# Second attention: the products with the values on two 64 column halves of the array

### What is the reference?

```python
k = x @ Wk
v = x @ Wv
q = jnp.einsum('btc,qcd->bqtd', x, Wq)
wei = jnp.einsum('bqtd,bsd->bqts', q, k) * scale
wei = jnp.where(causal, wei, -jnp.inf)
wei = jax.nn.softmax(wei, axis=-1)
out = jnp.einsum('bqts,bsd->btqd', wei, v)
out = out.reshape(b, t, -1)
return out @ Wp + bp
```

### What was edited?

The query tiles of a head are put into two groups, (0, 3, 4, 7) and (1, 2, 5, 6), laid side by side in `q_rows`. A chunk is one key tile with those query tiles of one group that may see it: 15 chunks a head, with as many columns in all as before. `v1` has 64 columns (32 values, 32 ones). Group 0 writes partitions 0 to 63 of the bank, group 1 partitions 64 to 127, so a head fills one bank, and the two banks go to heads in turn. The products of a head are issued in three batches (`WEIGH_AT`: after chunks 5 and 9, and after chunk 1 of the next head), alternating between the groups; each group has five `prob` buffers. ScalarE makes one copy a head into `stage`, and four transfers bring it to `att` and `sums`. The small transfers into `q_rows` move from GpSimd's queue to SyncE's, the gathers and the residual are spread differently over the heads, and all four pieces of the second half's normalisation now come after the last head.

```diff
-        v1 = sb("v1", [P, NT, P])
-        prob = [sb(f"prob{n}", [P, BANK]) for n in range(3)]
+        v1 = sb("v1", [P, NT, 2 * HD])
+        prob = [[sb(f"prob{side}{n}", [P, BANK]) for n in range(RING)] for side in range(2)]
+        stage = [sb(f"stage{n}", [P, BANK]) for n in range(2)]
...
-        chunks = [(half, t) for half in range(HALVES) for t in range(PER * (half + 1))]
+        tiles_of = ((0, 3, 4, 7), (1, 2, 5, 6))
+        TILE = tiles_of[0] + tiles_of[1]
+        PLACE = [TILE.index(i) for i in range(NT)]
+        chunks = [(side, t) for t in range(NT) for side in range(2) if t <= max(tiles_of[side])]
         NCH = len(chunks)
-
-        TILES_AT = {1: (0, 1), 2: (2, 3), 3: (4, 5), 4: (6,), 5: (7,)}
+        PER_SIDE = [sum(side == n for side, _ in chunks) for n in range(2)]
+
+        def first_column(side, t):
+
+            return sum(i < t for i in tiles_of[side]) * P
+
+        WEIGH_AT = {5: (0, (0, 1)), 9: (0, (2, 3)), 1: (1, (4, 5, 6, 7))}
+
+        TILES_AT = {1: (0, 1), 2: (2,), 3: (3,), 4: (4, 5), 5: (6,), 6: (7,)}
+        GATHER_AT = {0: (0, 1), 1: (2,), 2: (3,), 3: (4, 5), 4: (6,), 5: (7,)}
         NORMALISE_AT = 6
 
-        SCORES_AT = {0: (0, 1, 2), 1: (3, 4), 2: (5,), 3: (6,), 4: (7,)}
-        MAX_AT = 6
+        SCORES_AT = {0: (0, 1), 1: (2,), 2: (3,), 3: (4,), 5: (5,), 6: (6,), 7: (7,)}
+        MAX_AT = 8
...
+            def unstage(b, h):
+
+                wait_alone(sp, o_used, PRIMED + HEADS * b + h + 1)
+                rows = slice(h % PER * HD, (h % PER + 1) * HD)
+                for side in range(2):
+                    cols = slice(side * BANK, (side + 1) * BANK)
+                    for r, dst in enumerate((att, sums), 2 * side):
+                        sp.dma_start(dst[rows, h // PER, cols], stage[h % 2][r * HD:(r + 1) * HD, :]).then_inc(att_in[h % 2], 16)
...
-            def weigh(b, h, c):
+            def weigh(b, h, rows):
 
                 n = HEADS * b + h
-                half, t = chunks[c]
-                if t == 0 and h == 0:
-
-                    pe.wait_ge(z_done, PRIMED + NT * b)
-                if t == 0 and h:
-                    pe.wait_ge(o_used, PRIMED + HALVES * (n - 1) + half + 1)
-                pe.wait_ge(ex, PRIMED + NCH * n + c + 1)
-                off = max(0, t - PER * half) * P
-                nc.tensor.matmul(O[half][:, off:], v1[:, t, :], prob[c % 3][:, off:], start=(t == 0), stop=True,
-                                 skip_group_check=(t > 0)).then_inc(pv_ps, 1)
+                if rows[0] == 0:
+                    if h < 2:
+                        pe.wait_ge(z_done, PRIMED + NT * b)
+                    else:
+                        pe.wait_ge(o_used, PRIMED + n - 1)
+                for t in rows:
+                    for side in range(2):
+                        if (side, t) not in chunks:
+                            continue
+                        pe.wait_ge(ex, PRIMED + NCH * n + chunks.index((side, t)) + 1)
+                        off = first_column(side, t)
+                        nc.tensor.matmul(O[h % 2][2 * HD * side:2 * HD * (side + 1), off:], v1[:, t, :],
+                                         prob[side][(PER_SIDE[side] * h + t) % RING][:, off:], start=(t == 0), stop=True,
+                                         skip_group_check=(t > 0)).then_inc(pv_ps[side], 1)
...
-                    scores_T(b, h, 0)
                     for c in range(NCH):
-                        if c + 1 < NCH:
-                            scores_T(b, h, c + 1)
+                        scores_T(b, h, c)
                         if h + 1 < HEADS:
                             for i in SCORES_AT.get(c, ()):
                                 scores(b, h + 1, i)
...
-                        weigh(b, h, c)
+                        if c in WEIGH_AT and h >= WEIGH_AT[c][0]:
+                            weigh(b, h - WEIGH_AT[c][0], WEIGH_AT[c][1])
+                weigh(b, HEADS - 1, WEIGH_AT[1][1])
+
...
-            def copy_out(b, h, half):
-
-                act.wait_ge(pv_ps, PRIMED + NCH * (HEADS * b + h) + PER + half * (NCH - PER))
-                rows = slice(h % PER * HD, (h % PER + 1) * HD)
-                cols = slice(half * BANK, (half + 1) * BANK)
-                if h == 0 and half == 0:
-
-                    act.wait_ge(pr_ps, PRIMED + NT * b)
-                nc.scalar.activation(att[rows, h // PER, cols], O[half][:HD, :], ACT.Copy)
-                nc.scalar.activation(sums[rows, h // PER, cols], O[half][HD:2 * HD, :], ACT.Copy).then_inc(o_used, 1)
+            def copy_out(b, h):
+
+                for side in range(2):
+                    act.wait_ge(pv_ps[side], PRIMED + PER_SIDE[side] * (HEADS * b + h + 1))
+                act.wait_ge(att_in[h % 2], PRIMED + 64 * (HEADS // 2 * b + h // 2))
+                nc.scalar.activation(stage[h % 2][:], O[h % 2][:], ACT.Copy).then_inc(o_used, 1)
...
                 if earlier:
-                    normalise(b - 1, 1, 2)
+                    normalise(b - 1, 1, 0)
```

More of the change, by code:

```diff
@@ L1302, in heads_phase @@
     CHECK = ffn_weights.shape[1] // (batches * HEADS)
+    RING = 5
     SCALE = float(D) ** -0.5
@@ L1371, in heads_phase @@
         q_in = [sem(f"q_in{n}") for n in range(QB)]
+        att_in = [sem(f"att_in{n}") for n in range(2)]
+        pv_ps = [sem(f"pv_ps{side}") for side in range(2)]
         check_in = [sem(f"check_in{n}") for n in range(2)]
@@ L1429, in store, with stack, max_in @@
                 sp.dma_start(tokens(x3_out, b), out_row[:]).then_inc(x3_st, 16)
+            def stack(b, h, earlier=True):
+                if h >= QB:
+                    wait_alone(sp, st_ps, PRIMED + NCH * (HEADS * b + h - QB + 1))
+                elif earlier:
+                    wait_alone(sp, st_ps, PRIMED + NCH * (HEADS * (b - 1) + QB * (HEADS_IN[h] - 1) + h + 1))
+                rows = slice(h % PER * HD, (h % PER + 1) * HD)
+                for r, part in enumerate((q4_hi, q4_hi, q4_lo)):
+                    sp.dma_start(q_rows[h % QB][r * HD:(r + 1) * HD, :].bitcast(F32),
+                                 part[rows, h // PER, :].bitcast(F32)).then_inc(q_in[h % QB], 16)
+            def max_in(b, h):
+                n = HEADS * b + h
+                for r, (row, ready) in enumerate(((nmT_hi, nm_hi), (nmT_lo, nm_lo))):
+                    wait_alone(sp, ready, PRIMED + n + 1)
+                    sp.dma_start(q_rows[h % QB][3 * HD + r:3 * HD + r + 1, :].rearrange("o (t q) -> o t q", q=P).bitcast(F32),
+                                 row[:].bitcast(F32)).then_inc(nm_in[h % QB], 16)
+            def unstage(b, h):
+                wait_alone(sp, o_used, PRIMED + HEADS * b + h + 1)
+                rows = slice(h % PER * HD, (h % PER + 1) * HD)
+                for side in range(2):
+                    cols = slice(side * BANK, (side + 1) * BANK)
+                    for r, dst in enumerate((att, sums), 2 * side):
+                        sp.dma_start(dst[rows, h // PER, cols], stage[h % 2][r * HD:(r + 1) * HD, :]).then_inc(att_in[h % 2], 16)
             def sequence(b, earlier, more):
+                if not earlier:
+                    sp.wait_ge(q_lo, PRIMED + 1)
+                    stack(b, 0, False)
+                    stack(b, 1, False)
                 if more:
@@ L1434, in sequence @@
                     sp.dma_start(x1[:], tokens(x1_in, b + 1)).then_inc(x1_ld, 16)
+                max_in(b, 0)
                 for h in range(HEADS):
@@ L1440, in sequence @@
                     sp.dma_start(checked[:, h % 2], ffn_weights[:, bass.ds(n * CHECK, CHECK)]).then_inc(check_in[h % 2], 16)
+                    if h + 2 < HEADS:
+                        if h + 2 == PER:
+                            wait_alone(sp, q_lo, PRIMED + KD * b + 2)
+                        stack(b, h + 2, earlier)
+                    if h:
+                        unstage(b, h - 1)
                     if earlier and h == 3:
                         store(b - 1)
+                    if h + 1 < HEADS:
+                        max_in(b, h + 1)
+                    elif more:
+                        wait_alone(sp, q_lo, PRIMED + KD * (b + 1) + 1)
+                        stack(b + 1, 0)
+                if more:
+                    stack(b + 1, 1)
+                unstage(b, HEADS - 1)
             each_sequence(sp, sequence)
@@ L1446, in _, with gather @@
             sp.wait_ge(x3_st, PRIMED + 16 * batches)
+            for n in range(QB):
+                sp.wait_ge(nm_in[n], 32 * of_head(batches - 1, HEADS - QB + (n - HEADS) % QB))
         @block.gpsimd
         def _(pool):
[L1450 to L1455, removed]
+            def gather(t, c):
+                pool.indirect_dma_start(out=y[c][:, t, :], out_offset=None, in_=results,
+                                        in_offset=bass.IndirectOffsetOnAxis(ap=rows_now[c][:, t:t + 1], axis=0)
+                                        ).then_inc(y_in[t], 16)
@@ L1457, in _ @@
             pool.wait_ge(rows_ready, PRIMED + 1)
```

(104 more changed lines are left out.)

16 lines of the change are left out of this document (5 added, 11 removed).

### Where does the old version spend its time?

The page is one execution under the profiler, slowest core; times in us unless marked ns, Lnnn a source line. Parts: engine busy times, 40 slices in busy tenths (PEclk is TensorE's granted clock), DMA queues, the critical chain, the costliest instruction groups (busy, mean ns, idle before and its releaser), DMA issues. The chain is left out here.

```text
span 2260.9 us, 32665 instructions
## 1 busy us (share of the span) xinstructions
PE 1931.5 (85%) x10598; PEld 1543.1 (68%) x10599; DVE 1276.3 (56%) x2884; ACT 711.2 (31%) x1302; POOL 427.3 (19%) x404
## 2 busy tenths in 40 slices
PE   5988718888888992997997998984999999999996
PEld 4877618888888992555555555543778788788785
DVE  2566526666666566577676677563355355355353
ACT  2332202222222321453552553544222122122121
POOL 0033342222222003412312302101011011011010
PEclk9989859999999996999998999996999999999998
DMA  4112232222222113212321311205200000000000
GB/s 149 57 68 81 69 114 94 74 75 74 74 77 77 40 43 120 76 44 62 88 60 37 95 32 41 73 7 173 74 19 10 10 19 10 9 19 10 10 10 11
DMA packets 75538, 129.13 MB, mean 57 GB/s; under 512 B 9265, under 2 KB 58673, under 8 KB 73777
## 3 DMA queue, kind: packets, MB, share of 16 engines
q1 hardware_dynamic: 51040, 70.76, 9.7%
q0 software_dynamic: 14336, 47.50, 7.1%
q10 hardware_dynamic: 10064, 9.70, 1.2%
HBM read 80.49 MB, written 34.60 MB: 51 GB/s over the span
## 5 line engine op out<-in xcount | busy, mean ns | idle before, releaser
L1591 PE MATMUL mO<-mprob,mv 128*128 128x512 f32 (+3 forms) x768 | 333.3, 523 | 4.5 <-ACT mprob L1718 4.3
L1718 ACT ACTIVATE mprob<-mST 128x512 f32<-128x512 f32 (+3 forms) x384 | 183.3, 490 | 302.7 <-PE mST L1576 214.2
L1248 ACT ACTIVATE eh<-epsH,ebias 128x256 f32<-128x256 f32 x288 | 136.8, 475 | 407.0 <-PE epsH L1212 352.7
L192 PE MATMUL fmm<-fha,fh 128*128 128x512 f32 x1024 | 244.6, 398 | 12.1 <-ACT fh L287 6.6
L1853 DVE TENSOR_REDUCE mnmax<-mS 128x1 f32<-128x128 f32 (+7 forms) x256 | 188.0, 756 | 108.2 <-PE mS L1554 107.7
L192 PE MATMUL fmm<-fhb,fh 128*128 128x512 f32 x1024 | 242.0, 396 | 1.7 <-ACT fh L287 1.7
L1573 PE MATMUL mST<-mq_rows,mk_rows 128*128 128x512 f32 (+3 forms) x384 | 239.9, 635 | 3.0 <-DMA mq_rows<-mnmT_lo 3.0
L192 PEld LDWEIGHTS fmm<-fha,fh 128*128 128x128 f32 x1024 | 192.2, 189 | 64.5 <-ACT fh L287 7.1
L192 PEld LDWEIGHTS fmm<-fhb,fh 128*128 128x128 f32 x1024 | 191.5, 188 | 48.3 <-ACT fh L287 2.2
L327 ACT ACTIVATE fg<-fmm,fscl 128x512 f32<-128x512 f32 x128 | 88.0, 688 | 385.2 <-PE fmm L192 385.2
L277 POOL TENSOR_TENSOR fha<-fg,fha 128x512 fp32r<-128x512 f32 x64 | 82.5, 1290 | 603.9 <-ACT fha L297 603.9
(11 more groups left out here) (277 smaller groups left out, 4092.9 us busy)
## 6 DMA issues: line engine op xcount, KB each, us to landing
first_expert<-expert_weights_dram POOLq DMA_DIRECT2D x8, 2048.0 KB, 8.0
mchecked<-ffn_weights_dram SPq DMA_DIRECT2D x32, 352.0 KB, 3.0
fstaged<-ffn_weights_dram SPq DMA_DIRECT2D x20, 512.0 KB, 3.9
ex<-slots_dram SPq DMA_DIRECT2D x37, 256.0 KB, 2.6
results_dram<-ey ACTq DMA_DIRECT2D x37, 256.0 KB, 2.1
mq_rows<-mq_hi POOLq DMA_DIRECT2D x64, 128.0 KB, 2.6
axs<-xT_dram SPq DMA_DIRECT2D x4, 1024.0 KB, 7.1
axin<-x_dram SPq DMA_DIRECT2D x4, 1024.0 KB, 6.2
```

Of the source, the lines that this page charges most:

```text
L192: last = nc.tensor.matmul(ps, w, rhs[q][:, k, :], start=(k == 0 and q == 0), stop=(k == K - 1 and q == parts - 1))
L1248: nc.scalar.activation(h[:, m % 4], psH[m % 4][:], ACT.Relu, bias=bias[:, b, m:m + 1]).then_inc(h_act, 1)
L1591: nc.tensor.matmul(O[half][:, off:], v1[:, t, :], prob[c % 3][:, off:], start=(t == 0), stop=True, skip_group_check=(t > 0)).then_inc(pv_p ...
L1718: nc.scalar.activation(prob[c % 3][:, off:], ST[c % 2][:, off:], ACT.Exp).then_inc(ex, 1)
```

### How fast was the old version?

| | before |
|---|---|
| median of 3 runs | 2265.51 us (2261.78 to 2266.82) |
| profiled execution, its time | 2262.59 us |
| its span in the profile | 2260.9 us |
| TensorE matmul busy | 1931.5 us, 85% |
| VectorE busy | 1276.3 us, 56% |
| ScalarE busy | 711.2 us, 31% |

### What happened to the run time?

New time over old: 1.0381, so slower.

The kernel became slower: 2352.73 us (2348.04 to 2353.42) against 2266.16 us (2261.78 to 2267.24) of the kernel before, a ratio of 1.0381 with a 95% interval of 1.0362 to 1.0401. The profiled execution has a span of 2346.3 us, 85.4 us more than before.

What follows compares the result with a forecast made beforehand. The prediction took TensorE to set the pace in the second attention, 14.96 us a head. From 2265.5 us it took 96 us off for the heads and added 20 us for boundaries and end: 2190 us, range 2140 to 2278 us.

Steps and rivals of the forecast that it cites:

- products of 64 columns run at the same time on the two halves of the array: Second attention, products with the values: both halves stream at once, so 333.3 us could fall to about half, ceiling 167 us.
- The rival that the prediction named for a slower kernel: Second attention: halves do not stream together, products keep 10.4 us, chunks and boundary add; about 2300 us, slower 0.17.
- 0.6 us a chunk: Second attention, score banks: a 512 column chunk takes 1.22 us, so two banks give some 0.6 us a chunk.
- the 20 us of boundary: Two normalisation pieces moved out of the last head: about 4 us at three boundaries, 7 us at the end, 20 us.
- 3 us less in each head: Second attention: a head falls from 14.96 us to about 12 us, 96 us over 32 heads.
- The products cost 10.4 us a head and fall by some 5 us: Second attention, TensorE's products with the values: 10.4 us a head could halve, some 5 us less, not all coming out.
- 15 chunks at 0.6 us, batches partly hidden behind exponentials, 12 us a head: Second attention: 15 chunks take 9 us, three product bursts about 4 us partly overlap exponentials; about 12 us a head.
- must fit into the first nine chunks: Second attention: VectorE's maxima, 188.0 us or 5.9 us a head, must fit into a head's first nine chunks.
- Nothing on the clock: Second attention: the forecast's sum has no term for TensorE's granted clock.

### Why was the prediction wrong?

The prediction was 2190 us, faster; the kernel took 2352.7 us. Its idea that products of 64 columns run at the same time on the two halves of the array holds: two products of 512 columns, one in each half, took 1.08 us together, and one alone in one half 1.07 us. The rival that the prediction named for a slower kernel, halves that do not stream together, is not what happened. (At the prediction's own 0.6 us a chunk, three more chunks in 32 heads and the 20 us of boundary would have made 2343 us, and not the 2300 us that it gave. That this lies near the measured time is chance.)

**The main cause** is the order that came with it. The forecast wanted 3 us less in each head; the 22 intervals inside the sequences took 40 us more in all. The products are issued in three long batches a head, and TensorE, which runs in order, issues no scores meanwhile. VectorE and ScalarE run dry behind each batch, and TensorE then waits for them: 1.35 us for the maxima and about 1 us for exponentials in a head at full clock. That takes back what the products save: such a head takes 15.0 us, against 14.96 us before. And in 16 of the 22 intervals these waits bring the granted clock to its lower level, 1.2 GHz, for a part of the head, which then takes 16.4 us and more. With the waits filled by matmuls that nobody reads, the clock stayed at 1.00 and 29 of the 40 us were gone. With seven small batches a head instead of three and nothing else changed, the clock stayed at 1.00 in 20 of the 22 intervals, a head took 14.1 us and the kernel 2302.8 us (one run), 50 us less than the change. That is more than the 40 us lost inside the sequences. Even so the intervals inside the sequences were only 8 us under the kernel before, where 3 us a head would have made 66 us, and the kernel stayed 37 us slower than the kernel before: the intervals at the boundaries were as long as in the change, 41 us over the kernel before. Of these 41 us a part stays open (last point below).

Step by step:

- *The products cost 10.4 us a head and fall by some 5 us.* Mis-sized. The 10.4 us were the busy time of a group whose instructions overlap with the next ones. In a step of the kernel before that holds one transposed chunk and one product of 512 columns, 1.08 us pass from the start of one chunk to the start of the next. Single instructions of 512 columns start 0.23 us apart in the same trace (those for the next queries), which leaves some 0.85 us for the product; 4608 columns a head are nine of these, 7.7 us. After, the three batches take 4.74 us. So the saving was about 3.0 us, an estimate from these rows.
- *15 chunks at 0.6 us, batches partly hidden behind exponentials, 12 us a head.* This is the step that failed. A head took 15.0 us at full clock. The 0.6 us was, if anything, too much: it was read from a chunk of 512 columns, and 15 chunks share 4608 columns, 307 on average. But the batches were not hidden: ScalarE was idle 1.3 to 2.0 us at each. The maxima, which "must fit into the first nine chunks", did not fit, since two batches lie in that stretch. Issuing the next head's scores earlier took the wait for the maxima away (43.2 to 5.6 us in all) but added to the wait for exponentials (32.4 to 43.8 us), and gained only 10 us: the waits are coupled, and only the small batches shortened both (to 17.1 and 8.9 us). The price of going back from 64 to 128 columns was left out too. In the kernel before with the stationary values narrowed to 64 columns and nothing else changed, it was 0.23 us a product; three batches a head would make some 0.7 us, an estimate from that.
- *Nothing on the clock.* The prediction put the clock at nothing, though its new waits would make TensorE idle more often than in the dense heads at 1.00. In the change the clock fell in 16 of the 22 intervals inside the sequences. With the waits filled by matmuls that nobody reads it stayed at 1.00, and these intervals took 28.8 us less in all, with more work to do. Which pattern of waits brings it down stays open: with the next head's scores issued earlier TensorE was idle for less of a head (1.7 us instead of 2.4 us), and the mean clock of the slow heads was 0.80 or 0.81, where it was 0.90 in most of them.
- *20 us given back at the boundaries and the end.* Too little. The boundary intervals grew by 41 us. With the two pieces of the normalisation that the change moved there cut to one column each, these fell by 11.4 us and the kernel by 14 us, and from the last transpose of the maxima to the end the span grew by 6.7 us, where the forecast had 7 us. So this term was nearly right as far as it went. The other 30 us it did not see. In the first boundary the granted clock over the three intervals is 0.84, 0.74 and 0.78, where it was 1.00, 0.84 and 0.85. If every microsecond at the lower level cost half a microsecond, the three boundaries would have lost 13.5, 8.5 and 8.7 us more than before, 31 us in all: an upper bound from the rows by stretches, not shown by a run. The next sequence's rows are also ready later, 8.4 us after the last transpose of the maxima instead of 6.8 us, since the last residual tile is now computed behind that transpose. At the three boundaries TensorE waited 10.9 us for these rows and 7.4 us for the remainders split off them, where it was 2.0 and 2.7 us before. How the 30 us divide stays open.

The Trainium skill, on the page "TensorEngine Tiling (Array Packing)", section "Tiling Modes", says that different tiles can load and multiply in parallel, and that a change of the tiling mode drains the engine. The traces here agree with both: 1.08 us for two products in two halves against 1.07 us for one alone, and 0.81 us of idle weight loading behind a product of 512 columns.

### What carries over to other kernels?

When an in-order engine feeds two others, saving its time by collecting work into batches takes from them what it gives: look at what runs dry behind a batch before counting the saving. Take the price of an instruction from the step between two starts, not from the busy time of its group, where pipelined neighbours overlap. And where TensorE is dense and at full clock, look at what its new idle time does to the granted clock: here that was most of what the heads inside the sequences lost.

### What did the runs show of the hardware?

- A narrow product between full-width matmuls costs more than a full-width one: with 64 columns in one half and the order of the kernel before, a head took 17.74 us instead of 14.96 us, both at clock 1.00. In the kernel before the next weights are loaded 0.43 us after the start of a product of 512 columns (1306.58 to 1307.01 us); behind a narrow one they were loaded 1.00 us after its start, and the loading stood idle for 0.81 us.
- The halves need not be fed strictly in turn. Batches of eight instructions, four for one half and then four for the other, took the same 1.50 and 1.94 us as alternating ones. In the batch of fourteen, with eight for one half ahead, it was 2.00 us instead of 1.30 us, at a clock of 1.00 in both.
- Work that nobody reads can pay: some 15 per cent more matmul instructions in a head (86 against 74 or 75) kept the clock at 1.00 in 21 of the 22 intervals inside the sequences, and the kernel went from 2352.7 to 2335.3 us.
- Less idle time is not always a higher clock: with 1.7 us of idle time in a head instead of 2.4 us, the heads in which the clock fell had a mean of 0.80 or 0.81, where most had had 0.90.
